# Experts that read their tokens from one unpadded transposed block, and a weight ring of ten buffers

**Profiler page.** The page is one execution under the profiler, slowest core; times in us unless marked ns, Lnnn a source line. Parts: engine busy times, 40 slices in busy tenths (PEclk is TensorE's granted clock), DMA queues, the critical chain, the costliest instruction groups (busy, mean ns, idle before and its releaser), DMA issues.

```text
span 1269.1 us, 17579 instructions; the slowest of 8 cores (1250.2 to 1269.1 us)
## 1 busy us (share of the span) xinstructions
PE 1108.0 (87%) x5893; PEld 541.7 (43%) x5963; DVE 400.5 (32%) x858; ACT 304.2 (24%) x360; POOL 238.4 (19%) x292
## 2 busy tenths in 40 slices
PE   2989999999999999995899992979998896897990
PEld 1444444444444444442344442545544343443550
DVE  5456322234744444530046665111100000101113
ACT  5556434450000000121134431323211111112220
POOL 2001010010101000010000002344333323324331
PEclk9999999999999999997999995989999898898995
DMA  9998999999999999989989888896998999898976
GB/s 241 247 237 178 124 130 142 126 122 152 129 126 136 119 137 122 144 143 149 121 247 237 213 159 294 241 218 156 298 203 281 236 193 301 228 193 261 287 257 205
DMA packets 59313, 245.32 MB, mean 193 GB/s; under 512 B 11646, under 2 KB 22046, under 8 KB 50400
## 3 DMA queue, kind: packets, MB, share of 16 engines
q0 software_dynamic: 30272, 131.96, 65.3%
q1 hardware_dynamic: 24928, 75.53, 19.0%
q10 hardware_dynamic: 4032, 36.70, 8.6%
HBM read 358.24 MB, written 83.62 MB: 348 GB/s over the span
## 4 chain that ended last, share of the span: by engine, by line
PE 56%; DMA 29%; issue 6%; DVE 4%; another core or an unknown queue 2%; SPq 1%; ACT 1%; DVEq 0%; POOLq 0%; POOL 0%; ACTq 0%
PE ps L332 39%; DMA y<-yd 17%; PE ps L380 8%; PE ps L499 5%; DMA wr<-w_q 3%; DMA wr<-w_k 3%; DMA y<-xc 2%; PE ptr L462 2%; DMA xs<-x_all 1%; DVE xc L1082 1%; DVE xc L1084 1%; SPq L1332 1%; PE ptr L394 1%; DMA yd<-stg,dst 1%
## 5 line engine op out<-in xcount | busy, mean ns | idle before, releaser
L332 PE MATMUL ps<-xlnT,wr 128*128 128x512 bf16 x2504 | 560.7, 383 | 29.5 <-DMA wr<-w_q 17.0
L332 PEld LDWEIGHTS ps<-xlnT,wr 128*128 128x128 bf16 x2560 | 251.8, 99 | 333.8 <-issue 41.3
L499 PE MATMUL ps<-ring,xg 128*128 x1264 | 240.7, 345 | 14.8 <-ACT stg L671 9.6
L499 PEld LDWEIGHTS ps<-ring,xg 128*128 128x128 bf16 x1264 | 120.7, 100 | 114.4 <-issue 34.1
L1220 POOL DMA_INDIRECT yd<-stg,dst x115 | 118.5, 1030 | 267.5 <-ACT stg L671 238.3
L380 PE MATMUL ps<-wo,yT 128*128 128x512 bf16 x498 | 112.3, 379 | 2.0 <-ACT yT L617 1.2
L1082 DVE TENSOR_TENSOR xc<-xc,y 128x832 f32<-128x832 f32 x14 | 14.4, 1025 | 308.7 <-DMA y<-yd 302.5
L671 ACT ACTIVATE stg<-ps,gs 128x416 f32<-128x416 f32 (+1 forms) x79 | 47.0, 601 | 199.6 <-DMA yd<-stg,dst 151.2
L499 PE MATMUL ptr<-ring,xg 128*128 x384 | 77.4, 359 | 19.8 <-DMA ring<-e_w,wid 16.1
L801 DVE SCALAR_TENSOR_TENSOR pb<-ps,bcol,kT 128x512 bf16<-128x512 f32 x64 | 47.9, 750 | 110.6 <-PE ps L332 110.6
L554 ACT ACTIVATE kT<-ps,bcol 128x512 bf16<-128x512 f32 x64 | 43.8, 685 | 125.7 <-PE ps L332 125.7
(11 more groups left out here) (180 smaller groups left out, 711.6 us busy)
## 6 DMA issues: line engine op xcount, KB each, us to landing
e_wb<-e_w POOLq DMA_DIRECT2D x36, 832.0 KB, 34.7
ring<-e_wb ACTq DMA_DIRECT2D x16, 1664.0 KB
xs<-x_all SPq DMA_DIRECT2D x16, 1024.0 KB, 14.1
y<-yd SPq DMA_DIRECT2D x28, 416.0 KB
wr<-w_k POOLq DMA_DIRECT2D x16, 512.0 KB, 32.2
wr<-w_v POOLq DMA_DIRECT2D x16, 512.0 KB, 23.5
wo<-w_o POOLq DMA_DIRECT2D x4, 2048.0 KB, 59.4
wr<-w_q POOLq DMA_DIRECT2D x16, 512.0 KB, 25.2
```

Source lines behind the costliest of these rows:

```text
L332: mm = te.matmul(ps[:, :], self.wr[w_buf(seq)][:, dc, :], xh[:, dc, lo:lo + CH], start=(dc == 0), stop=(dc == ND - 1))
L499: te.matmul(ps[:, 0:W], self.xg[j][:, dc * 128:(dc + 1) * 128], self.ring[:, bass.ds(v - self.RB, W * 2)].bitcast(BF16), start=(dc == 0), ...
```

**Starting point.**

- runs: 1264.98, 1255.99, 1262.33 us; median 1262.33 us
- profiled execution: its time, its span: 1270.64 us, 1269.1 us
- TensorE busy over the span: 1108.0 us (87%)
- first expert matmul, end of chunk 0, last expert matmul: 791.8, 898, about 1236 us
- 940 to 1235 us: TensorE busy, granted clock, DMA engines busy: 259.4 of 295 us, 0.92, 0.92
- traffic 890 to 1235 us: 85.7 MB, 248 GB/s
- share of 16 engines there: GpSimd's queue, ScalarE's, SyncE's: 44.6%, 24.4%, 23.0%

**Reference program.**

```python
x = x + attn(layernorm(x))            # linear attention with rope, W_in, W_out
xf = layernorm(x).reshape(-1, 2048)
logits = xf @ gate_w.T
top_w, top_i = top_k(logits, 2); top_w = softmax(top_w)
y = einsum('td,edo->eto', xf, expert_w) + expert_b
x = x + einsum('te,eto->to', gates, y)
```

**Modification.** The 2,048 pairs are gathered in 16 blocks without padding, over five raw buffers, and their transposes go into one block `xgt` of 2,048 columns. A slot still is 128 rows of one expert and there are still 23, but it reads 128 columns of `xgt` from a column offset in a register; what it reads past its expert's last row is not scattered. The ring has ten buffers and turns by two from chunk to chunk: experts 0 and 1 of the next chunk go into the two free ones by a plain load, experts 2 to 5 by indirect loads at the former points when expert e-2 is done, 6 and 7 by ScalarE's queue after slots 19 and 20. The index of the gather gets a calculation of its own, ahead of the scatter's. The bias matmul takes 128 rows, zero beyond the eighth.

```diff
+NP = 10
+NX = 16
+NRAW = 5
-def buf(e):
-    return (e + 4) % 8
+def place(c, e):
+    return (7 - e + 2 * c) % NP
...
-            if c == 0:
-                te.wait_ge(S("trea"), j + 1)
-                te.wait_ge(S("treb"), j + 1)
+            if c == 0:
+                te.wait_ge(S("trea"), min(j + 1, NX))
+                te.wait_ge(S("treb"), min(j + 1, NX))
...
+            base = aw[j] if j else ad[1]
+            if c > 0:
+                te.reg_alu(base, base, 2 * (1 if j else c) * RS - self.RB, ALU.add)
+                te.reg_alu(base, base, NP * RS, ALU.mod)
+                te.reg_alu(base, base, self.RB, ALU.add)
             for dc in range(ND):
-                r = at[j]
+                rw, rx = base, ax[j]
                 if dc > 0:
-                    te.reg_alu(ad[dc], at[j], dc * W * 2, ALU.add)
-                    r = ad[dc]
+                    te.reg_alu(ad[0], base, dc * W * 2, ALU.add)
+                    rw = ad[0]
+                if dc > 0 and j > 0:
+                    te.reg_alu(ad[1], ax[j], dc * T * 2, ALU.add)
+                    rx = ad[1]
...
-                te.matmul(ps[:, 0:W], self.xg[j][:, dc * 128:(dc + 1) * 128],
-                          self.ring[:, bass.ds(v - self.RB, W * 2)].bitcast(BF16),
+                te.matmul(ps[:, 0:W], xt.bitcast(BF16),
+                          self.ring[:, bass.ds(w - self.RB, W * 2)].bitcast(BF16),
                           start=(dc == 0), stop=False)
...
-                if c == 0 and j + 2 < NS:
+                if c == 0 and j + 2 < NX:
                     transpose3(j + 2)
...
+        for i in range(2 * NTO):
+            v.tensor_scalar(out=self.oh2[:, i, :], in0=sm["iota_f"][:, :], scalar1=sm["lo2"][:, i:i + 1],
+                            scalar2=None, op0=ALU.is_equal)
...
+        def load_plain(c, e):
+            g.dma_start(out=self.wbuf(c, e), in_=self.e_w[c][NE - 1 - e]).then_inc(self.d_e[e], 16)
...
                 if c < NC - 1:
+                    if j == (0 if c else NX - 2):
+                        if c == 0:
+                            g.wait_ge(S("tr3"), 2 * NX)
+                        load_plain(c + 1, 0)
+                    if j == (1 if c else NX - 1):
+                        load_plain(c + 1, 1)
                     if j in EARLY:
-                        load(c + 1, EARLY.index(j), 0)
+                        load(c + 1, EARLY.index(j) + 2, 0)
                     if j in LATE[:len(EARLY)]:
-                        load(c + 1, LATE.index(j), 1)
+                        load(c + 1, LATE.index(j) + 2, 1)
...
-                if c < NC - 1 and j in LATE[len(EARLY):]:
-                    load_bf16(c + 1, LATE.index(j))
+                if c < NC - 1 and j in LATE[4:6]:
+                    load_bf16(c + 1, LATE.index(j) + 2)
...
-                s.wait_ge(S("mm"), G_E + (NC - 1) * NS + LATE[0] + 1)
+                s.wait_ge(S("mm"), G_E + (NC - 1) * NS)
                 y_in(13)
                 y_in(14)
```

More of the change, by code:

```diff
@@ L133, in declare @@
         self.x2T = sb("x2T", [128, ND, 128], BF16, B + 196 * K)
-        def slot(j):
-            return B + (4 * j if j < 18 else 180 + 4 * (j - 18)) * K
-        self.xg = [sb(f"xg{j}", [128, D], BF16, slot(j)) for j in range(NS)]
+        self.XB = B
+        self.XL = B + 254
+        self.xgt = sb("xgt", [128, ND * T * 2 + 256], U8, self.XB)
+        self.raw = [sb(f"raw{i}", [128, D], BF16, B + (180 + 4 * i) * K) for i in range(NRAW)]
         self.RB = B + 76 * K
-        self.ring = sb("ring", [128, 8 * RS], U8, self.RB)
+        self.ring = sb("ring", [128, NP * RS], U8, self.RB)
@@ L150, in declare @@
-        EB = Z + 3 * 3328
-        self.eb = [sb(f"eb{i}", [NE, 416], BF16, EB + 832 * i) for i in range(2)]
-        self.fin = [[sb(f"fin{g}_{k}", [128, 2, 384], F32, B + 3072 * (3 * g + k)) for k in range(3)]
-                    for g in range(NG)]
+        GAP = B + 64 * K + 256
+        self.stg = [sb(f"stg{i}", [128, 416], F32, Z + 1664 * i) for i in range(NSTG)]
+        self.stg0 = self.stg + [sb(f"stg{NSTG + i}", [128, 416], F32, GAP + 2304 + 1664 * i) for i in range(4)]
+        self.xc = [sb(f"xc{i}", [128, 2, 416], F32, GAP + 3328 * i) for i in range(2)]
@@ new lines, in declare @@
+        self.y0 = sb("y0", [128, 2, 416], F32, GAP + 6656)
+        self.y1 = sb("y1", [128, 2, 416], F32, Z + 6656)
+        EB = Z + 3 * 3328
+        self.eb = [sb(f"eb{i}", [128, 416], BF16, GAP + 9984 + 832 * i) for i in range(2)]
+        self.oh2 = sb("oh2", [128, 2 * NTO, 128], BF16, GAP + 2304)
+        self.h0 = sb("h0", [128, 2 * NTO, NX], BF16, GAP + 6400)
+        self.hot2 = sb("hot2", [128, 2 * NTO, 2, NX], BF16, GAP + 6912)
+        self.fin = [[sb(f"fin{g}_{k}", [128, 2, 384], F32,
+                        self.RB + (5 * RS + 3072 * g if k == 0 else 3072 * (2 * g + k - 1)))
+                     for k in range(3)] for g in range(NG)]
@@ L187, in declare @@
             ("gsum", [128, NS], F32), ("low", [128, 2 * NE, NE], F32), ("cmp", [128, NS, NE], F32),
-            ("early", [128, NE], F32), ("wrow", [128, NE], F32), ("skip", [128, 2, NE], F32), ("ends", [128, NE], F32),
+            ("early", [128, NE], F32), ("wrow", [128, NE], F32), ("skip", [128, 2, NE], F32),
+            ("low2", [128, NE, NE], F32), ("start", [128, NE], F32), ("pos", [128, 2 * NTO], F32),
+            ("lo2", [128, 2 * NTO], F32), ("hi2", [128, 2 * NTO], F32), ("j128", [128, NX], F32),
+            ("tkg", [128, 2 * NTO], F32), ("map2", [128, 2, NX], F32), ("qs0", [128, NE], F32),
+            ("rx", [128, NS], F32), ("jr128", [128, NS], F32),
         ])
@@ L212, in declare @@
         self.d_wo = [sem(f"d_wo{i}") for i in range(4)]
-        self.d_first = {e: sem(f"d_first{e}") for e in range(4, NE)}
+        self.d_e = [sem(f"d_e{e}") for e in range(NE)]
+        self.d_first = {e: sem(f"d_first{e}") for e in (4, 5)}
         self.d_pc = [sem(f"d_pc{i}") for i in range(NE)]
@@ L217, in declare @@
         self.d_sx = [sem(f"d_sx{i}") for i in range(2)]
-        self.d_xg = [sem(f"d_xg{i}") for i in range(NS)]
+        self.d_xg = [sem(f"d_xg{i}") for i in range(NRAW)]
         self.d_y = [sem(f"d_y{i}") for i in range(NSTG)]
@@ L233, in declare @@
                   "sq", "add", "ss", "nrm", "vp", "avec", "qev", "qr", "xi", "xev",
-                  "stat2", "std2", "nm2", "xln2", "xln2b", "tr2", "tre2", "tre2b", "lg", "lgc", "msk", "pp", "rw", "oh", "hot", "ix",
+                  "stat2", "std2", "nm2", "xln2", "xln2b", "tr2", "tre2", "tre2b", "lg", "lgc", "msk", "pp", "rw", "oh", "hot", "ix", "hot2", "ix2", "ebz",
                   "idx", "tab", "wid", "tr3", "trea", "treb", "dst", "yev",
@@ L264, in x_read, with wbuf, xg @@
         return self.d_x[(t - 9) % 3], 16 * ((t - 9) // 3 + 3)
-    def wbuf(self, i, c):
-        return self.ring[:, RS * i:RS * i + ND * WC[c] * 2].bitcast(BF16)
+    def wbuf(self, c, e):
+        o = RS * place(c, e)
+        return self.ring[:, o:o + ND * WC[c] * 2].bitcast(BF16)
+    def xg(self, b, t):
+        return self.xgt[:, 0:ND * T * 2].bitcast(BF16).rearrange("p (a b) -> p a b", a=ND)[
+            :, 8 * b:8 * b + 8, t * 128:(t + 1) * 128]
     def ps_tr(self, i):
@@ L272, in landed @@
     def landed(self, c, e):
-        return 16 * (w_total(buf(e)) + (1 if e < 4 else 0) + c * (2 if e < len(EARLY) else 1))
+        return 16 * ((e not in (4, 5)) + c * (2 if 2 <= e < 6 else 1))
     def stage(self, n):
@@ L438, in pe @@
         prefix(7)
+        te.wait_ge(S("hot2"), 1)
+        for i in range(2 * NTO):
+            mm = te.matmul(self.psm[:, 256:256 + 2 * NX], self.oh2[:, i, :],
+                           self.hot2[:, i, :, :].rearrange("p a b -> p (a b)"),
+                           start=(i == 0), stop=(i == 2 * NTO - 1))
+        mm.then_inc(S("ix2"), 1)
+        RV = bass.RuntimeValue
+        aw = [None] + [te.alloc_register(f"aw{j}") for j in range(1, NS)]
+        ax = [None] + [te.alloc_register(f"ax{j}") for j in range(1, NS)]
+        ad = [te.alloc_register(f"ad{i}") for i in range(2)]
+        te.wait_ge(S("tab"), 1)
+        te.reg_load(aw[1:], sm["tab"][0:1, 1:NS])
+        te.reg_load(ax[1:], sm["tab"][0:1, NS + 1:2 * NS])
         te.wait_ge(S("oh"), NTO)
@@ L447, in pe, with transpose3 @@
         mm.then_inc(S("ix"), 1)
[L449 to L456, removed]
+        def transpose3(t):
+            te.wait_ge(self.d_xg[t % NRAW], 16 * (t // NRAW + 1))
             for b in range(2):
-                if j > 0:
-                    te.wait_ge(S("trea" if b == 0 else "treb"), j)
+                if t > 0:
+                    te.wait_ge(S("trea" if b == 0 else "treb"), t)
                 for i in range(8):
@@ L491, in expert @@
                 te.wait_ge(self.d_eb[c % 2], 16 * (c // 2 + 1))
+            base = aw[j] if j else ad[1]
+            if j == 0:
+                te.reg_load([base], sm["tab"][0:1, 0:1])
+            if c > 0:
+                te.reg_alu(base, base, 2 * (1 if j else c) * RS - self.RB, ALU.add)
```

(167 more changed lines are left out.)

57 lines of the change are left out of this document (15 added, 42 removed).

**Effect.** The edit cost 1.9% of the run time.

| | before | after |
|---|---|---|
| median | 1261.62 us (4 runs) | 1286.65 us (4 runs, 1282.2 the lowest) |
| ratio after/before | | 1.0191, 95% interval 1.013 to 1.0252 |
| profiled execution: time, span | 1270.64, 1269.1 us | 1289.71, 1288.1 us |
| TensorE's waits for the ring, 890 to 1240 us, mean of 8 cores | 26.8 us | 1.6 us |
| the same, for staging | 4.4 us | 9.6 us |

The kernel is slower by 1.9%. In one run of after (1424.42 us) the cores of one die show a granted clock near 0.85 in place of 0.96; all ratios in this text leave such runs out, the medians do not, and without it the median of after is 1283.59 us. The page of after, its slowest core (5): instructions, the busy tenths of TensorE and of the DMA engines, and the chain.

A forecast was written before the change was run, and what follows sets the result against it. From 790 us on, TensorE's path with weight stalls beside a combine held by DMA engines 92% busy; 1262 - 7.5 (transposes) + 3.3 (index) - 16 (end's share of TensorE's gain) = 1242 us, range 1218 to 1272.

The forecast's parts named there:

- TensorE's issue: Strongest way to slower: matmuls of 0.186 us taking 0.21, 1,840 of them costing 44 us, about 1290 us; slower chance 0.20.
- the sum of 1242 us: Whole kernel: 1262 - 7.5 + 3.3 - 16 = 1242 us.
- its two reasons: Ahead of each TensorE matmul two register additions, and both its operands at register addresses.
- Ring waits go almost entirely: TensorE from 790 us on: two more buffers issue loads some two experts earlier, removing nearly all 19.7 us of ring waits.
- The wait for staging stays or grows: TensorE's 9.6 us staging wait stays or grows, as experts 4 and 5 move to GpSimd's queue ahead of the scatters.
- The end gets 16 of TensorE's 20 to 25 us: Kernel end: a TensorE path shorter by 20 to 25 us is paid out only in part, 16 us.
- the sign, DMA engines 92% busy: At the combine, whose rounds wait some 25 us each for blocks read back, since DMA engines are 92% busy.
- Seven transposes less, 7.5 us: Chunk 0, TensorE's path: seven transposes of a slot go away, 1.07 us each, 7.5 us.
- 3.3 us for the gather's index: Added ahead of the gather's index: sixteen more one-hot rows, 0.41 us for two, 3.3 us on the path.

**Why the prediction was wrong: TensorE's issue, and a floor that was already reached.**

The main cause of the slowdown is the second register addition ahead of each matmul. With a fixed stationary operand and without that addition the kernel took 0.9997 of the time before; with the addition alone back, its result unused, 1.0166; the change as a whole 1.0191. A slot (16 matmuls for 128 rows of one expert and one for the bias) takes 3.64 us with it and 2.76 (384 columns) or 2.99 us (416) without. A stationary operand at a register's address, but without the addition, costs nothing measurable (1.0001).

The second half is why the rest brought no gain. Without the addition TensorE is faster than before and the end is the same: it waits 43.9 us for weights (the ring) and for staging buffers from 890 to 1240 us, while the DMA engines are 92 to 94% busy (900 to 1200 us, all cores). Of what was tried against that, only less data moved the end: with half the bytes of two of the eight experts left out the ratio was 0.9885.

Point by point:

- *TensorE's issue as the strongest way to slower, 0.21 us a matmul, about 1290 us, chance 0.20.* This is what happened: 3.64 us by 17 is 0.214 us, and the time 1286.65 us. The mechanism stood there, but the sum of 1242 us had no term for it. Of its two reasons only the addition counts, the register's address does not. That the time came so near to 1290 us is in part luck: that figure was 1242 us and 44 for the issue, where the runs give no gain and some 21 us for the issue. Against the kernel without the addition the slots of chunks 1 to 4 are 69 times 0.65 and 23 times 0.88 = 65 us longer, of which the end shows 1.7%, those 21 us. About 33 of the other 44 went into waits that a faster TensorE has anyhow: 43.9 us for staging and ring in the mean of 8 cores there, 11.2 in the kernel after. The granted clock is lower there too (0.93 against 0.97, 900 to 1200 us, core 1); what that makes was not measured apart.
- *Ring waits go almost entirely.* In the kernel after they do, from 26.8 to 1.6 us. The step took this for a gain of the deeper ring; but the deeper ring without the addition leaves 14.6 us of ring waits and 29.3 us of staging waits. With the addition alone back the ring waits are 1.6 us again: the slower slots emptied them.
- *The wait for staging stays or grows, as experts 4 and 5 move to GpSimd's queue.* It grows, from 4.4 to 9.6 us, and to 29.3 without the addition, but not for that reason: with these two experts' loads on ScalarE's queue it was 31.9 us. With the loads of experts 0 and 1 taken away from a chunk's start it was 0.7.
- *"The end gets 16 of TensorE's 20 to 25 us."* This is the step of the sum that failed, beside the missing term for the issue: it gets none. The prediction named the sign, DMA engines 92% busy, and then still paid a part out. Three runs without the addition show it. With two of eight loads moved to another queue the ratio was 1.0071; with two moved ten slots and more later 1.0006, and waits of 30 us for staging became 56 us for the ring; only with half the bytes of two experts left out did it fall, to 0.9885. On queues, the Trainium skill ("DMA: Bandwidth & Descriptors", section "Issuing engines are not separate DMA queues") says that DMAs of all issuing engines end on the same 16 engines and interleave; the run with the moved loads agrees, 45.7 us of waits against 43.9. The run with fewer bytes moved as many packets (58,305), so its gain is the bytes'; whether by a shorter load of those two experts or by room for all others was not separated.
- *Seven transposes less, 7.5 us.* They are gone and chunk 0 is shorter by more than that: from its first to its last bias matmul core 1 took 102.7 us before, 91.2 after and 86.9 without the addition. But with those 86.9 us the kernel as a whole took 0.9997 of the time before: nothing of it reaches the end.
- *3.3 us for the gather's index.* From the last prefix matmul to the first expert matmul it is 22.1 us before (769.67 to 791.77) and 25.9 after (774.35 to 800.22, below), so 3.8 us more. The size is right, the reason only in part. In the timeline of after, all engines:

```profile
774.35 0.17 PE L437 MATMUL psm<-sb,oneb 128*128 128x8 bf16 x1
...
779.07 2.69 DVE L1034 TENSOR_SCALAR oh<-iota_f,lo 128x128 bf16<-128x128 bf16 x16
...
788.05 0.53 DVE L1092 TENSOR_TENSOR hot<-hot,tk 128x368 bf16<-128x368 bf16 x1
...
793.76 1.09 PE L473 MATMUL psm<-hot,oh 128*128 128x69 bf16 x16 [10.74 <-issue]
...
800.22 5.47 PE L535 MATMUL ps<-ring,xgt 128*128 x16
```

  The sixteen one-hot rows take 2.69 us; then TensorE stands 5.2 us after its last input (788.6) before L473. Its program has the loads of 44 registers there; that they are the wait was not tried alone.

Not settled: the "issue" pauses, stops inside slots in which TensorE waited for nothing that the profile shows, 14 to 21 us in the kernel after on cores 4, 5 and 7 and about 2 on cores 0 to 3. The two slowest cores are among the three. The run without the addition has 23.3 us of them on core 5 and almost none on most others, so the addition alone doesn't explain them. They bear on the 1.9%: in the runs that the ratio counts, cores 5 and 7 of the kernel after took 1283.6 and 1277.4 us in the mean, cores 0 to 3 1261.2. With only the addition back, cores 0 to 3 took 1272.5 us in the mean (1257.2 in the kernel before, timed with it), and core 0 of the profiled run 1277.2 with 2.2 us of pauses. So the addition costs time without them too; how much of the change's 1.9% is theirs is open.

**What to carry to other kernels.**

Count the register instructions between two matmuls as part of TensorE's time: a slot whose time no longer depends on the matmul's width, as here, points to issue as its bound, and an address worth one addition may be worth working out elsewhere. Before a wait is booked as a gain, look at what would be the next limit: with the DMA engines over 90% busy in that stretch, a wait removed came back under another name. Where a shorter engine path doesn't move the end, take away bytes in an experiment before orders and queues are changed.

**What the runs showed of the hardware.**

- A register addition on TensorE's sequencer costs at least 59 ns where it isn't hidden: 15 of them took a slot from 2.76 to 3.64 us, and the shorter one was still bound by the matmuls (2.99 us with 416 columns, longer by the ratio of the widths). The first addition per matmul is hidden under 0.162 us of matmul (2.76 by 17), the second is not. The Trainium skill ("Advanced Engine Details and Errata", section "Sequencer Loop") says that the sequencer pushes engine instructions into a queue and runs control instructions in its own microcode; if the addition is one of the latter, these slots agree, as they lengthen by an instruction that keeps no engine busy.
- A slot of 416 columns takes 3.20 us in the kernel before and 2.99 us in the kernel after without the second addition, both with one addition a matmul. In the trace the bias matmul of 8 rows is followed by the next one after 0.27 us (1203.01 to 1203.28), that of 128 rows after 0.16 (1202.04 to 1202.20). Its weight load begins with the matmul itself at 8 rows (both at 1205.98) and 0.16 us ahead of it at 128 (1204.64 against 1204.80). That the 8 rows are the reason was not tried alone.
